# Candidates' rows loaded through ScalarE's queue instead of SyncE's

**Profiler page.** How to read it: one execution, slowest core, us unless ns; L and a number is a source line. 1 busy time by engine, 2 the same in 40 slices (tenths; PEclk the granted TensorE clock), 3 DMA queues, 4 the chain that set the end, 5 groups by cost and what they waited for, 6 DMA issues and landing times. The chain is left out here.

```text
span 44.8 us, 793 instructions; the slowest of 8 cores (43.5 to 44.8 us)
## 1 busy us (share of the span) xinstructions
PE 27.6 (62%) x196; PEld 22.6 (50%) x196; DVE 29.0 (65%) x153; ACT 23.5 (52%) x84; POOL 20.8 (46%) x51
## 2 busy tenths in 40 slices
PE   0999002999999999599619939079998540000000
PEld 0997002787999993499119823077993510000000
DVE  2000006999969969999789999599999939200000
ACT  0480000030887437627299779989979988500000
POOL 4830000009999089078977597594396420000000
PEclk9999999999999999999999999965589999965555
DMA  0058998999999989999999999989997979999710
GB/s 0 0 121 261 264 219 290 322 296 344 300 311 336 337 318 278 263 311 362 388 333 384 358 322 315 369 256 384 413 424 326 417 285 391 388 355 351 296 59 4
DMA packets 3798, 13.16 MB, mean 294 GB/s; under 512 B 594, under 2 KB 594, under 8 KB 3794
## 3 DMA queue, kind: packets, MB, share of 16 engines
q1 hardware_dynamic: 3600, 13.11, 86.5%
q10 hardware_dynamic: 194, 0.01, 0.3%
HBM read 8.92 MB, written 4.19 MB: 293 GB/s over the span
## 5 line engine op out<-in xcount | busy, mean ns | idle before, releaser
L299 POOL TENSOR_TENSOR pool_product<-clicked,v_h 128x256 f32<-128x256 f32 x12 | 8.9, 764 | 9.4 <-ACT v_h L651 7.5
L680 ACT ACTIVATE out<-wide_ps,scale 128x256 f32<-128x256 f32 x24 | 9.8, 470 | 0.5 <-DVE scale L470 0.4
L557 PE MATMUL wide_ps<-ones 128*128 128x128 f32 x54 | 8.3, 323 | 1.2 <-POOL ones L278 1.2
L399 DVE CUSTOM_DVE_ANT_0 cand<-cand,v_c_ps 128x256 f32<-128x256 f32 x23 | 8.9, 400 | 0.0
L557 PEld LDWEIGHTS wide_ps<-ones 128*128 128x128 f32 x54 | 7.8, 233 | 1.2 <-POOL ones L278 1.2
L390 DVE CUSTOM_DVE_ANT_0 product<-clicked,v_h_ps 128x256 bf16<-128x256 f32 x20 | 7.7, 407 | 0.5 <-ACT keep L658 0.4
L613 PE MATMUL wide_ps<-user,spread_to 128*128 128x256 f32 x16 | 5.5, 472 | 3.9 <-ACT user L668 3.9
L305 POOL TENSOR_TENSOR cand<-cand,v_c 128x256 f32<-128x256 f32 x9 | 6.4, 734 | 1.4 <-DMA cand<-in_cand_dram 1.4
L613 PEld LDWEIGHTS wide_ps<-user,spread_to 128*128 128x128 f32 x16 | 3.2, 222 | 6.2 <-ACT user L668 5.8
L641 ACT ACTIVATE product<-pool_product 128x256 bf16<-128x256 f32 x12 | 5.0, 417 | 1.7 <-POOL pool_product L299 1.7
L619 PEld LDWEIGHTS user_ps<-ones 128*128 128x128 f32 x36 | 5.4, 224 | 0.3
(11 more groups left out here) (58 smaller groups left out, 37.7 us busy)
## 6 DMA issues: line engine op xcount, KB each, us to landing
clicked<-in_clicked_dram SPq DMA_DIRECT2D x8, 512.0 KB, 12.3
cand<-in_cand_dram SPq DMA_DIRECT2D x8, 512.0 KB, 17.5
out_dram<-out SPq DMA_DIRECT2D x8, 512.0 KB, 5.0
w_sb<-in_w_dram SPq DMA_DIRECT2D x1, 512.0 KB, 6.1
vectors_sb<-in_vectors_dram ACTq DMA_DIRECT2D x1, 2.0 KB, 6.3
masks_u<-in_masks_dram ACTq DMA_DIRECT2D x1, 8.0 KB, 6.6
bias_terms<-in_b_dram ACTq DMA_DIRECT2D x1, 0.0 KB
```

The source lines that it names most:

```text
L299: nc.gpsimd.tensor_tensor(pool_product[k][:, n, :], clicked_sb[k][:, i, :], v_h[:], ALU.mult).then_inc(h_multiplied, 1)
L399: last = nc.vector.tensor_tensor_reduce(out=cand_sb[k][:, i, :], in0=cand_sb[k][:, i, :], in1=v_c_ps, scale=1.0, scalar=0.0, op0=ALU.mult, ...
L557: nc.tensor.matmul(wide_ps[0][:, 0:P], ones[:, 0:P], ones[:, 0:P], start=True, stop=True)
L680: nc.scalar.activation(out_sb[k][:, i, :], wide_of(k, i // ROWS), ACT.Copy, scale=scale[k][:, i:i + 1]).then_inc(users_taken, 1)
```

**Old kernel.**

| What | Value |
|---|---|
| median of 3 runs (lowest, highest) | 47.08 us (46.96, 48.27) |
| time of the profiled execution | 46.56 us |
| span of its slowest core (all cores) | 44.8 us (43.5 to 44.8) |
| busy: PE, DVE, ACT, POOL | 62%, 65%, 52%, 46% of the span |
| transfers of the core | 13.16 MB, mean 294 GB/s; 8.92 MB read, 4.19 MB written |
| SyncE's queue (q1) | 13.11 MB, 86.5% of the time of 16 engines |
| issue to landing, median: clicked, cand, out | 12.3, 17.5, 5.0 us |
| GpSimd idle until clicked rows landed, until candidates' rows landed | 1.9 us, 1.4 us |
| first and last store issued | 25.1 us, 38.8 us |

**Computes.**

```python
v_c = W1[:, :d].T @ w2
v_h = W1[:, d:].T @ w2
bias = jnp.dot(w2, b1) + b2[0]
scores = jnp.einsum('bcd,d->bc', cand, v_c)[:, :, None] + jnp.einsum('bhd,d->bh', clicked, v_h)[:, None, :] + bias
neg = jnp.finfo(scores.dtype).min
scores = jnp.where(mask_hist[:, None, :], scores, neg)
weights = jax.nn.softmax(scores, axis=-1)
weights = jnp.where(mask_cand[:, :, None], weights, 0.0)
user_vector = jnp.einsum('bch,bhd->bcd', weights, clicked)   # (512, 64, 256) float32
```

**Change tried.** The loads of the candidates' rows leave SyncE's program, which issues w1, the four clicked chunks and later the stores. ScalarE's program issues them on its own queue, two transfers at each of four points: chunk 0 after v_c is copied, chunk 1 after the last sum of the clicked rows of chunk 1, chunks 2 and 3 after the first sum of the clicked rows of the same chunk. Tiles, semaphores and all arithmetic stay.

```diff
--- before.py
+++ after.py
@@ -253,17 +253,9 @@
                     half = slice(g * ROWS, (g + 1) * ROWS)
                     sp.dma_start(clicked_sb[k][:, half, :], clicked_v[k][:, g]).then_inc(clicked_in[k][g], 16)
 
-            def load_cand(k):
-                for g in range(GROUPS):
-                    half = slice(g * ROWS, (g + 1) * ROWS)
-                    sp.dma_start(cand_sb[k][:, half, :], cand_v[k][:, g]).then_inc(cand_in[k][g], 16)
-
             sp.dma_start(w1_sb[:], w1_v).then_inc(w1_in, 16)
-            load_clicked(0)
-            for k in range(1, CHUNKS):
+            for k in range(CHUNKS):
                 load_clicked(k)
-                load_cand(k - 1)
-            load_cand(LAST)
 
             for k in range(CHUNKS):
                 for g in range(GROUPS):
@@ -627,6 +619,12 @@
 
         @block.scalar
         def _(act):
+
+            def load_cand(k):
+                for g in range(GROUPS):
+                    half = slice(g * ROWS, (g + 1) * ROWS)
+                    act.dma_start(cand_sb[k][:, half, :], cand_v[k][:, g]).then_inc(cand_in[k][g], 16)
+
             act.dma_start(vectors_sb[:], vectors).then_inc(vectors_in, 16)
             act.dma_start(masks_u8[:], masks).then_inc(masks_in, 16)
 
@@ -651,6 +649,7 @@
             nc.scalar.activation(v_h[:], v_h_ps, ACT.Copy).then_inc(v_h_ready, 1)
             act.wait_ge(v_c_found, 1)
             nc.scalar.activation(v_c[:], v_c_ps, ACT.Copy).then_inc(v_c_ready, 1)
+            load_cand(0)
             for n in range(2):
                 sum_clicked(0, n)
             act.wait_ge(masks_turned, 1)
@@ -682,6 +681,7 @@
 
             for n in range(len(POOLED_CLICKED[1])):
                 sum_clicked(1, n)
+            load_cand(1)
             clicked_exponentials(0)
             sum_cand(0, 0)
             sum_cand(0, 1)
@@ -690,6 +690,7 @@
             clicked_exponentials(1)
             for k in range(2, CHUNKS):
                 sum_clicked(k, 0)
+                load_cand(k)
                 sum_clicked(k, 1)
                 cand_exponentials(k - 2)
                 sum_clicked(k, 2)
```

**Predicted.** Transfers (0.95 to 1.00 busy from 4 to 16 us) and VectorE's and GpSimd's work on landing rows were taken to run close together; +2.0 late chunk, +0.8 issues, -1.2 regained gave +1.6 us: 48.6 us, range 46.2 to 50.2 us.

**Effect.** Slower: a run takes 9.2% more time than it did.

| | before | after |
|---|---|---|
| median of 6 runs (lowest, highest) | 47.02 us (46.26, 48.27) | 51.3 us (50.53, 51.65) |
| profiled execution | 46.56 us | 50.58 us |
| span of its slowest core (all cores) | 44.8 us (43.5 to 44.8) | 48.8 us (44.4 to 48.8) |
| SyncE's queue, ScalarE's queue | 13.11 MB, 0.01 MB | 8.91 MB, 4.21 MB |
| issue to landing, median: clicked, cand, out | 12.3, 17.5, 5.0 us | 10.6, 7.5, 4.3 us |

The ratio of after to before is 1.092, with a 95% interval of 1.075 to 1.109: slower by about 9%, 4 us.

The account below looks back on a forecast made before the run.

Parts of the forecast that it names:

- the late chunk costs 2.0 us: Candidates' chunk 0, issued after v_c, shares transfers with clicked chunks; second half lands near 20 us, VectorE idle: +2.0 us.
- eight issues on ScalarE cost 0.8 us: Eight load issues of 0.6 to 0.7 us enter ScalarE's program; first pair overlaps the wait, last delays about 1 us: +0.8 us.
- 1.2 us come back from earlier clicked chunks and a shorter drain: On SyncE's queue, clicked chunks 2 and 3 come earlier and the drain of stores is shorter: -1.2 us.
- chunks 1 to 3 come about in time: Candidates' chunks 1 to 3, issued at ScalarE's later points, should land about when wanted; no cost counted.
- two queues keep the transfer engines fuller: Strongest other way: stores freed from candidates' loads, chunk 0 in time, end 1.2 us earlier, 45.9 us; faster given 0.18.

**Why the prediction was right in its direction and too small.**

The kernel became 9.2% slower (51.3 us beside 47.02 us; interval 7.5 to 10.9%). The forecast was 48.6 us, at most 50.2 us: the right direction, and the right mechanism for the main loss, at less than half the size.

The main cause: on one queue the chunks arrived in the order in which the engines consume them. After the change the candidates' chunk 0 is issued only when v_c is known, while the other queue still holds clicked chunks that are wanted later, and its bytes have to share the transfers with those. On the slowest core VectorE took up its second half at 22.83 us, beside 17.74 us on the slowest core of before; its last instruction started 4.57 us later, and the profiled execution took 4.02 us more (50.58 beside 46.56 us). (On the very same core the chunk was taken up at 17.73 us before, so the 5.1 us do not come of comparing two cores.) With this one chunk moved and every other load left as it was, the kernel took 49.88 us beside 46.65 to 47.15 us, and on all eight cores it needed 18.7 to 18.8 us from that product to VectorE's last instruction, however late the chunk came (19.9 to 24.2 us).

- *Step "the late chunk costs 2.0 us"*: the term that was mis-sized, and the step that failed. It measured 22.83 - 17.74 = 5.1 us. The forecast let the bytes flow from 13.5 us, share evenly at 329 GB/s and land near 20 us. The even share held: 0.97 and 0.90 MB from 14 to 20 us. Two things failed. Issued at 10.19 us, a good microsecond sooner than assumed, the queue still moved nothing before 14 us, and the rate from there was 313 GB/s, so 1.05 MB had moved by about 21.1 us and not by 19.9 us. And the landing lags behind the bytes: the second half was taken up only at 22.83 us, 1.7 us later, a term that the forecast did not have. Part of the next chunk moved in that time, but it need not be the reason: with chunk 0 alone on the queue and nothing behind it, its bytes had moved by 22.7 us on one core and VectorE waited for it until 24.16 us, 1.5 us more. Total bytes over rate is too early.
- *Step "eight issues on ScalarE cost 0.8 us"*: nothing of it was seen on the path. An issue took 0.33 to 0.69 us, 0.40 us in the median, where 0.6 to 0.7 us were assumed. The first pair (10.19 to 11.03 us) fell into ScalarE's wait for GpSimd, the last (31.0 to 31.9 us) ran beside its output activations, which went on without a gap. When all eight were issued in a row, they did hold ScalarE for 4.8 us and VectorE, for want of the masks, for 5.0 us, until 16.87 us; chunk 0's second half, at 22.65 us, came later still.
- *Step "1.2 us come back from earlier clicked chunks and a shorter drain"*: between the two slowest cores 1.1 us came back, 0.5 us from chunk 0's second half to VectorE's last instruction (19.43 us before, 18.91 us after) and 0.6 us from there to the end of the span (7.63 and 7.06 us). So the sum is 5.1 + 0 - 1.1 = 4.0 us, where the forecast had 2.0 + 0.8 - 1.2 = 1.6 us. That this term came out is partly luck: over the cores the first part runs from 19.1 to 20.9 us and the second from 6.1 to 7.6 us before the change, and on the core that is the slowest after, nothing came back in all. GpSimd's wait for clicked rows did fall, from 1.9 to 0.5 us, but that it was on the path is not shown.
- *Step "chunks 1 to 3 come about in time"*: true only behind a late chunk 0, whose delay hides theirs, and even then one core waited 1.76 us for chunk 3. With chunk 0 put back on SyncE's queue the kernel was still 6.3% slower (interval 4.0 to 8.6%): clicked chunk 2 came 2.5 us late, since the candidates' chunk 1 shared with it, and the candidates' chunk 3, issued at 28.5 us, came 1.8 us late. The two losses don't simply add up: each alone is some 6% (chunk 0's from one execution), both are 9%.
- *The strongest other way, "two queues keep the transfer engines fuller"*: it did not happen. With two queues at work the slowest core moved 313 GB/s from 14 to 20 us; in the same stretch before, with one, it was 307 GB/s, and after the change, while only one was at work (8 to 14 us), 332 GB/s. The Trainium skill's page "DMA: Bandwidth & Descriptors", section "Issuing engines are not separate DMA queues", says that transfers from any engine run on the same 16 transfer engines and interleave, and that a second issuing engine saves only issue time. By that rule, the trace agrees: 313 and 307 GB/s.

That the order of the bytes makes such a loss without ScalarE or its queue is shown by the kernel with every load on SyncE's one queue, issued early, but the clicked chunks first: it took 53.05 us, 14.6% more. That the bytes beside chunk 0 delay it after the change is shown by holding back the clicked chunk 3 until chunk 0 was there: chunk 0's second half was then taken up at 20.2 us at the latest, not at 23.4 us, and on a core that issued it at 10.18 us, as the slowest core of after did at 10.19 us, at 19.58 us and not at 22.83 us. The time was then 6.3% above before (4.4 to 8.1%, from two executions), and not the old one, as later chunks were late in turn.

Issuing earlier on the same queue only moved the loss. With chunk 0 issued as soon as the weights (w1) had landed, it was taken up by 19.9 us on every core, but on the slowest core GpSimd waited 3.5 us and VectorE 3.3 us for the clicked chunk 1, which now shared the transfers with it, and the time stayed 8.6% above before. There TensorE's granted clock was 0.50 from 20 to 25 us and VectorE waited 3.1 us for its sums, which may have a part; how much of the time each took was not separated.

Of the 5.1 us by which chunk 0 came later, about 3.2 us went when the 1 MB of clicked chunk 3 was held back. How the rest divides among the late issue, the 4 us in which the queue moved nothing and the other clicked bytes stays open: no kernel issued chunk 0 late with nothing beside it.

**What to carry to other kernels.**

When the transfers are full, the order in which bytes are asked for is the schedule: one queue in the order of use keeps it, two queues beside each other give half of the rate to bytes that can wait. Before a load is moved to another queue, write down for each chunk when it is wanted and which bytes of the other queue stand beside it, and allow for the time between its last bytes and its landing (1.5 and 1.7 us on the two cores where it was read). Undoing one part of such a change does not show its share by subtraction, since a first stall hides later ones.

**What was not expected of the hardware.**

- A transfer issued on an empty queue beside a full one moved nothing for about 4 us (issued at 10.19 us, first bytes after 14 us), and for 5 us where chunk 0 was issued when w1 had landed (4.45 us, first bytes after 9.5 us). Issued at 31.02 us, with the other queue busy less than half of the time, its first bytes came after 33.5 us, 2.5 us later. The reason was not tried.
- Before the change the moment at which v_c is ready differed between cores by 4 us (7.3 to 11.3 us), and the spans by only 1.3 us (43.5 to 44.8 us). With the candidates' issue tied to v_c (6.8 to 11.0 us) the spread went into the result: chunk 0 was taken up at 19.1 us on the earliest core and at 23.4 us on the latest, and the spans ran from 44.4 to 48.8 us.
- After TensorE had been busy only 0.93 of 4 us (16 to 20 us), its granted clock was 0.52, near the lower of its two levels, from 20 to 25 us, where it had been 1.00 before the change. VectorE had no wait for TensorE on that core, so it cost nothing that shows there.
